# Set-up of a graph kernel: feature and weight loads, largest feature and scales moved ahead of the gathered codes

### What does this kernel compute?

```python
def reference(x, src, dst, ...):
    x = layernorm(x + L0(x, src, dst))   # 4 times: segment_sum(x[src], dst) / deg @ Wl.T + bl + x @ Wr.T, norm, relu
    x = layernorm(x + L1(x, src, dst))   # relu(segment_sum(x[src] @ W.T + b, dst) / counts)
    x = layernorm(x + L2(x, src, dst))   # attention over the edges, batch norms, two dense layers
    x = layernorm(x + L3(x, src, dst))   # relu((x + segment_sum(x[src], dst) / counts) @ W.T + b)
    return x
```

### Which lines change?

The diff touches only the set-up block. SyncE's queue starts the loads of x right behind the destination list and then waits for the codes; ScalarE's queue starts the loads of the weights right behind the source list, with the warm-up copy and its part of the code writes behind them. GpSimd does the all-reduce of the largest feature before the gathers. VectorE does the reduction over x ahead of its edge checks, then the bounds and the scales, and then all of `select` and `decode`. No instruction is added or taken away.

```diff
--- before.py
+++ after.py
@@ -271,11 +271,11 @@
                 @block.sync
                 def _(sp):
                     load_rows(sp, dst_rows, dst, dst_in)
-                    sp.wait_ge(code_ready, 1)
-                    sp.dma_start(code_d[:, 0:LANES].rearrange("(g r) p -> r g p", r=ROWS), code[:, :, :]).then_inc(code_out, 16)
                     x_tiles = x.rearrange("(t p) c -> p t c", p=TILE)
                     for rows in SPRAY:
                         sp.dma_start(xf[rows, :, :], x_tiles[rows, :, :]).then_inc(x_in, 16)
+                    sp.wait_ge(code_ready, 1)
+                    sp.dma_start(code_d[:, 0:LANES].rearrange("(g r) p -> r g p", r=ROWS), code[:, :, :]).then_inc(code_out, 16)
                     sp.wait_ge(dstN_ready, 1)
                     sp.dma_start(dstf_d, dstN[:, :]).then_inc(setup_out, 16)
                     sp.wait_ge(srci_ready, 1)
@@ -289,13 +289,6 @@
                 @block.scalar
                 def _(act):
                     load_rows(act, src_rows, src, src_in)
-                    act.wait_ge(warm_ready, 1)
-                    S.copy(warm[:, 0:1], warm[:, 1:2])
-                    act.wait_ge(code_ready, 1)
-                    act.dma_start(code_d[0:ROWS - 1, LANES:2 * LANES], code[1:ROWS, 0, :]).then_inc(code_out, 16)
-                    act.dma_start(code_d[ROWS - 1:CH - 1, LANES:2 * LANES].rearrange("(g r) p -> r g p", r=ROWS),
-                                  code[:, 1:ROWG, :]).then_inc(code_out, 16)
-
                     act.dma_start(w_raw[:, 0:4, :], Wl.rearrange("l o c -> o l c")).then_inc(w_in, 16)
                     act.dma_start(w_raw[:, 4:8, :], Wr.rearrange("l o c -> o l c")).then_inc(w_in, 16)
                     act.dma_start(w_raw[:, 8, :], W1g).then_inc(w_in, 16)
@@ -304,6 +297,12 @@
                                   ln_w.rearrange("l c -> (l c)").unsqueeze(0).to_broadcast([128, 4 * C])).then_inc(w_in, 16)
                     act.dma_start(lnb_all[:, :, :].rearrange("p l c -> p (l c)"),
                                   ln_b.rearrange("l c -> (l c)").unsqueeze(0).to_broadcast([128, 4 * C])).then_inc(w_in, 16)
+                    act.wait_ge(warm_ready, 1)
+                    S.copy(warm[:, 0:1], warm[:, 1:2])
+                    act.wait_ge(code_ready, 1)
+                    act.dma_start(code_d[0:ROWS - 1, LANES:2 * LANES], code[1:ROWS, 0, :]).then_inc(code_out, 16)
+                    act.dma_start(code_d[ROWS - 1:CH - 1, LANES:2 * LANES].rearrange("(g r) p -> r g p", r=ROWS),
+                                  code[:, 1:ROWG, :]).then_inc(code_out, 16)
 
                     act.wait_ge(edges_t, 1)
                     S.copy(dstN[:, 0:CH], ps[4][:, 0:CH]).then_inc(dstN_ready, 1)
@@ -339,15 +338,14 @@
                     iota(iota_kp[:, :, :].rearrange("p (s d) w -> p s d w", d=WN), [[1, NT], [NT, WN], [0, BATCH]], 0, 0)
                     iota(iota_tp[:, :, :], [[1, TILE], [0, BATCH]], 0, 0)
 
+                    pool.wait_ge(absmax_ready, 1)
+                    G.partition_all_reduce(absmax_r[:, :], absmax[:, :], 128,
+                                           bass.bass_isa.ReduceOp.absmax).then_inc(absmax_all, 1)
                     pool.wait_ge(code_out, 48)
                     pool.wait_ge(chunk0_ready, 1)
                     for j in range(WBLK):
                         G.indirect_dma_start(out=got[:, j, :], out_offset=None, in_=code_d[0:CH - 1, :],
                                              in_offset=bass.IndirectOffsetOnAxis(ap=chunk0[:, j:j + 1], axis=0)).then_inc(got_in[j], 16)
-
-                    pool.wait_ge(absmax_ready, 1)
-                    G.partition_all_reduce(absmax_r[:, :], absmax[:, :], 128,
-                                           bass.bass_isa.ReduceOp.absmax).then_inc(absmax_all, 1)
 
                 @block.vector
                 def _(dve):
@@ -382,6 +380,10 @@
                     dve.wait_ge(chunk0_counted, 1)
                     V.tensor_scalar(chunk0[:, :], ps[3][0:TILE, 0:WBLK], float(CH - 2), None, ALU.min).then_inc(chunk0_ready, 1)
 
+                    dve.wait_ge(x_in, 32)
+                    st.run(V.tensor_reduce(out=absmax[0:TILE, 0:1], in_=xf[:, :, :], axis=AX.XY, op=ALU.max,
+                                           apply_absolute_value=True))
+                    V.tensor_copy(absmax[:, 1:2], absmax[:, 0:1]).then_inc(absmax_ready, 1)
                     dve.wait_ge(limits_ready, 1)
                     dve.wait_ge(dstN_ready, 1)
                     by_group = lambda tile: tile.rearrange("p (g k) -> p g k", k=GRP)
@@ -397,48 +399,13 @@
                     st.done(V.tensor_scalar(edge_ok[:, 2:3], edge_ok[:, 0:1], 0.0, None, ALU.is_lt))
                     st.run(V.tensor_scalar(edge_ok[:, 3:4], edge_ok[:, 1:2], 0.0, None, ALU.is_ge))
                     st.done(V.tensor_tensor(edge_ok[:, 4:5], edge_ok[:, 2:3], edge_ok[:, 3:4], ALU.add))
-
-                    dve.wait_ge(x_in, 32)
-                    st.run(V.tensor_reduce(out=absmax[0:TILE, 0:1], in_=xf[:, :, :], axis=AX.XY, op=ALU.max,
-                                           apply_absolute_value=True))
-                    V.tensor_copy(absmax[:, 1:2], absmax[:, 0:1]).then_inc(absmax_ready, 1)
-
-                    def select(j):
-
-                        dve.wait_ge(got_in[j], 16)
-                        st.run(V.tensor_scalar(got[:, j, :], got[:, j, :], start_code[:, j:j + 1], 2.0 * WCODES, ALU.subtract, ALU.min))
-                        st.run(V.tensor_scalar(far[:, j, :], got[:, j, 0:LANES], 0.0, FAR, ALU.is_lt, ALU.mult))
-                        st.run(V.tensor_tensor(far[:, j, :], far[:, j, :], got[:, j, 0:LANES], ALU.add))
-                        V.scalar_tensor_tensor(sel[:, j, :], got[:, j, LANES:2 * LANES], -float(TILE), far[:, j, :],
-                                               ALU.max, ALU.min).then_inc(sel_ready, 1)
-
-                    def decode(cols, bank, hits):
-
-                        st.run(V.tensor_scalar(dec[:, cols], bank, -float(TILE // 2), 1.0 / TILE, ALU.add, ALU.mult))
-                        st.run(V.tensor_scalar(kint[:, cols], dec[:, cols], MAGIC, None, ALU.add))
-                        st.run(V.tensor_scalar(kcol[:, cols], kint[:, cols], -MAGIC, None, ALU.add))
-                        st.done(V.scalar_tensor_tensor(slcol[:, cols], kcol[:, cols], -float(TILE), bank, ALU.mult, ALU.add))
-                        st.run(V.tensor_scalar(dec[:, cols], kcol[:, cols], 0.0, None, ALU.is_ge))
-                        st.run(V.scalar_tensor_tensor(kint[:, cols], kcol[:, cols], float(WKEYS), dec[:, cols], ALU.is_lt, ALU.mult))
-                        st.done(V.tensor_reduce(out=hits, in_=kint[:, cols], axis=AX.X, op=ALU.add))
-
-                    for j in range(WBLK - 1):
-                        select(j)
-                    split = (WBLK - 1) * TILE
-                    dve.wait_ge(sel_turned, WBLK - 1)
-                    decode(slice(0, split), ps[6][:, 0:split], edge_ok[:, 6:7])
-                    select(WBLK - 1)
                     dve.wait_ge(w_in, 16 * 6)
                     for l in range(3):
                         st.done(V.tensor_reduce(out=bound[:, l:l + 1], in_=lnw_all[:, l, :], axis=AX.X, op=ALU.max,
                                                 apply_absolute_value=True))
                         st.done(V.tensor_reduce(out=bound[:, 4 + l:5 + l], in_=lnb_all[:, l, :], axis=AX.X, op=ALU.max,
                                                 apply_absolute_value=True))
-                    dve.wait_ge(sel_turned, WBLK)
-                    decode(slice(split, NW), ps[7][:, 0:TILE], edge_ok[:, 7:8])
                     st.wait()
-                    V.tensor_tensor(edge_ok[:, 5:6], edge_ok[:, 6:7], edge_ok[:, 7:8], ALU.add).then_inc(edge_ok_ready, 1)
-
                     st.run(V.tensor_scalar(reach[:, 0:3], bound[:, 0:3], LN_BOUND, None, ALU.mult))
                     st.run(V.tensor_tensor(reach[:, 4:7], reach[:, 0:3], bound[:, 4:7], ALU.add))
                     st.run(V.tensor_copy(bound[:, 1:4], reach[:, 4:7]))
@@ -450,9 +417,40 @@
                     st.run(V.memset(inv_alpha[:, 4:8], 1.0 / ALPHA_LN))
                     V.reciprocal(alpha[:, :], inv_alpha[:, :]).then_inc(alpha_ready, 1)
 
-                    st.done(V.memset(verdict[:, :], 0.0))
                     for l in range(5):
                         V.tensor_scalar(ident_a[:, l, :], ident[:, 0:TILE], inv_alpha[:, l:l + 1], None, ALU.mult)
+
+                    def select(j):
+
+                        dve.wait_ge(got_in[j], 16)
+                        st.run(V.tensor_scalar(got[:, j, :], got[:, j, :], start_code[:, j:j + 1], 2.0 * WCODES, ALU.subtract, ALU.min))
+                        st.run(V.tensor_scalar(far[:, j, :], got[:, j, 0:LANES], 0.0, FAR, ALU.is_lt, ALU.mult))
+                        st.run(V.tensor_tensor(far[:, j, :], far[:, j, :], got[:, j, 0:LANES], ALU.add))
```

(50 more changed lines are left out.)

### What does the profiler show before the change?

How to read it: one execution, slowest core, us unless ns; L and a number is a source line. 1 busy time by engine, 2 the same in 40 slices (tenths; PEclk the granted TensorE clock), 3 DMA queues, 4 the chain that set the end, 5 groups by cost and what they waited for, 6 DMA issues and landing times. The chain is left out here.

```text
span 1355.0 us, 18544 instructions
## 1 busy us (share of the span) xinstructions
PE 997.1 (74%) x6074; PEld 622.7 (46%) x6074; DVE 872.7 (64%) x2140; ACT 527.2 (39%) x1014; POOL 414.3 (31%) x516
## 2 busy tenths in 40 slices
PE   1389989999999997985555555566565566377994
PEld 1268845555556554455333333334343333255453
DVE  4879936734444466466477777778777777738233
ACT  1289912111111111013555655556556555344011
POOL 3000000000000000001477777777777777500000
PEclk9999999999999998997666667666667665679997
DMA  6000060000000000002533333333333333345100
GB/s 166 14 1 1 1 226 15 1 9 0 9 1 0 20 19 20 8 1 69 158 102 105 106 106 103 106 106 106 106 106 106 105 106 105 86 114 106 30 17 25
DMA packets 49794, 87.83 MB, mean 65 GB/s; under 512 B 12430, under 2 KB 35489, under 8 KB 49460
## 3 DMA queue, kind: packets, MB, share of 16 engines
q0 software_dynamic: 20608, 55.20, 14.2%
q1 hardware_dynamic: 26610, 29.96, 8.2%
q10 hardware_dynamic: 2492, 1.61, 0.5%
HBM read 70.74 MB, written 15.98 MB: 64 GB/s over the span
## 5 line engine op out<-in xcount | busy, mean ns | idle before, releaser
L1446 POOL DMA_INDIRECT counts_all<-kv_d,counts_all x416 | 395.9, 952 | 154.4 <-issue 145.8
L871 PE MATMUL bank<-counts_all,parts 125*128 (+2 forms) x2100 | 413.7, 356 | 27.7 <-DVE parts L1067 9.7
L871 PEld LDWEIGHTS bank<-counts_all,parts 125*128 125x128 f16 x2100 | 192.1, 98 | 233.8 <-issue 21.5
L1586 PE MATMUL bank<-counts_all 125*128 125x128 f16 x1230 | 132.9, 287 | 80.2 <-ACT counts_all L1652 79.5
L1332 POOL IOTA iota_n<- 128x256 f16 x1 | 0.3, 350 | 563.3 <-POOLq L855 563.3
L1586 PEld LDWEIGHTS bank<-counts_all 125*128 125x128 f16 x1230 | 109.1, 132 | 124.0 <-ACT counts_all L1652 123.8
L1575 PE MATMUL bank<-rel_rows,ident_h 104*128 104x512 f16 x104 | 57.9, 557 | 125.5 <-ACT away L1642 124.8
L1601 PE MATMUL bank<-counts_all,parts 128*128 128x272 f16 x615 | 139.0, 386 | 13.6 <-DVE counts_all L1494 11.5
L1516 DVE TENSOR_TENSOR counts_all<-counts_all,bank 128x512 f32<-128x512 f32 x104 | 71.5, 687 | 119.1 <-DMA counts_all<-kv_d,counts_all 119.1
L1003 DVE SCALAR_TENSOR_TENSOR shared<-bank,inv_alpha,inv_deg 128x500 f32<-128x500 f32 (+1 forms) x42 | 28.6, 681 | 147.2 <-PE bank L900 142.3
L670 PE MATMUL bank<-parts 128*125 128x125 f16 x625 | 102.7, 324 | 11.8 <-DVE parts L589 11.8
(11 more groups left out here) (241 smaller groups left out, 1217.6 us busy)
## 6 DMA issues: line engine op xcount, KB each, us to landing
counts_d<-counts_all SPq DMA_DIRECT2D x1, 6835.9 KB
counts_all<-kv_d,counts_all POOLq DMA_INDIRECT x416
counts_all<-counts_d SPq DMA_DIRECT2D x1, 6152.3 KB
kv_d<-counts_all SPq DMA_DIRECT2D x6, 448.0 KB
q_d<-counts_all SPq DMA_DIRECT2D x1, 1562.5 KB
x<-in_x SPq DMA_DIRECT2D x6, 250.0 KB
out<-z SPq DMA_DIRECT2D x6, 250.0 KB
inv_deg<-in_x SPq DMA_DIRECT2D x1, 1400.0 KB
```

What stands on the lines that cost most here:

```text
L871: last = T.matmul(agg_ps[p][:, 0:w], pin[:, s, part, :], counts[:, s, bass.ds(b * BLK, w)], start=(s + part == 0), stop=(s + part == NT))
L1446: G.indirect_dma_start(out=out_rows, out_offset=None, in_=table_d, in_offset=bass.IndirectOffsetOnAxis(ap=index, axis=0)).then_inc(signal, 16)
L1586: last = T.matmul(pick_ps[n % DEEP][:, k * C:(k + 1) * C], ohT[n % DEEP][:, tile - GTILES[n][0], k, :], Q[:, tile, part, :], start=(tile = ...
```

### How long did it take before?

| what | before |
|---|---|
| time, median of 3 runs (lowest to highest) | 1355.93 us (1353.52 to 1356.5) |
| the profiled execution's own time | 1356.92 us |
| its span | 1355.0 us, granted TensorE clock 0.827 |
| set-up block: first instruction of the next block on SyncE's queue | 52.32 us |
| DVE busy in the whole span | 872.7 us (64%) |
| PE busy in the whole span | 997.1 us (74%) |

### Faster or slower?

About level: a run takes 0.31% less time than it did.

| | before | after |
|---|---|---|
| time, median of 10 runs (lowest to highest) | 1356.01 us (1352.94 to 1357.25) | 1351.13 us (1349.39 to 1352.52) |
| the profiled execution's own time | 1356.92 us | 1351.82 us |
| its span | 1355.0 us | 1349.9 us |
| granted TensorE clock in it | 0.827 | 0.794 |
| first instruction of the next block on SyncE's queue | 52.32 us | 48.38 us |

The ratio is 0.9969, with a 95% interval of 0.9959 to 0.9979: the kernel became faster by 4.2 us (2.8 to 5.6). The medians of the two rows lie 4.9 us apart. 8.4 us had been forecast (1355.93 to 1347.5).

A forecast was written before the change was run, and what follows sets the result against it. VectorE, idle until x lands, was taken to bound the set-up block's second half. With x at about 18 us the block would end near 43.5 instead of 52.06, 8.5 us less: 1347.5 us, range 1343.5 to 1354.

The forecast's parts named there:

- what bounds the set-up: Set-up block, second half: VectorE idle until x lands at 30.09 us, then working almost without a gap; block ends at 52.06.
- the work behind x: Set-up block after x lands: largest feature, edge checks, bounds, scales, then selects and decodes (12.7 us); end near 43.5 us.
- when x lands: Set-up loads: 2.78 MB at 247 GB/s take 11.3 us, plus latency and sharing; x lands at about 18 us.
- a hole into which the loads could be moved: Set-up, 4 to 11 us: DMA engines busy for 5% only, so the loads of x and weights fit there.
- The rival: Set-up: all-reduce holds GpSimd some 14 us, gathers start about 36, time about 1362 us; slower by over 0.2%: 0.07.

### Why the forecast had the mechanism right and the size wrong

**The main cause.** The kernel became faster because the load of x begins at 2.42 us, behind the destination list, instead of at 11.62 us, behind the codes, and the weights at 3.63 instead of 12.25 us: VectorE starts on x at 22.21 us instead of 30.09, and the set-up block, which every engine must finish, gives way to the next one at 48.38 us instead of 52.32, 3.94 us earlier. Of this the earlier loads alone gave 2.26 us; the new order of work, which alone gave nothing, added the rest. The gain stayed at about half of the forecast because x landed 4.2 us later than forecast, held up by one DMA engine. Two transfers of 103 rows of 512 bytes each, the tails of the two edge lists, run through one of the sixteen DMA engines, and x's share on that engine queues among them: all but two of the 30 increments of x's semaphore had come by 17.31 us, the last at 22.18 us. With these two transfers cut into 96 and 7 rows, and nothing else changed, x landed at 17.05 us, the next block started at 43.33 us, and the kernel took 1347.92 us.

**Right: what bounds the set-up.** The forecast was that VectorE's wait for x and the work behind it set the block's end. Both kernels show it: VectorE stands idle until x has landed, and works most of the time afterwards (in the kernel after for 22.66 of the 25.91 us up to the block's end).

**Right: the work behind x.** The forecast put the end of the block 25.5 us behind x's landing (18 to 43.5). Measured were 22.21 to 48.12, which is 25.9 us; the selects and decodes took 13.2 us instead of 12.7. In the run with the tails cut it is 17.05 to 43.06, 26.0 us.

**Wrong: when x lands.** The forecast put it at about 18 us, from 2.78 MB at 247 GB/s and some microseconds of latency and sharing. It was 22.21 us. The step that failed was the reading of the stretch between 4 and 11 us as a hole into which the loads could be moved, because the DMA engines were busy for only 5% of it. A share of 5% is the mean of sixteen engines, and here it was the work of one: 200 rows one behind the other, 5.5 us of one engine. VectorE can start only when the last part of x is in; so the loads moved at 232 GB/s into the hole, and x's share on that engine came about 5 us behind the rest (22.18 against 17.31 us). The other parts of the term held: with the two tails spread x landed at 17.05 us, near the forecast 18. The 4.2 us on this term are most of the 4.6 us by which the set-up's gain (3.94 us) fell short of 8.5; the rest is the 0.4 us behind x.

**Not seen: what the loads do to the edge lists.** The same engine has to bring the tail of the source list, and with x's rows taking turns on it the list came at 13.66 instead of 10.08 us, so that the codes were written 3.6 us later. In the kernel after this was covered, since the gathers wait for x and the all-reduce anyway (26.94 us). With the loads moved and the work left in its old order the gathers waited for the codes until 26.21 us, and the next block started at 50.06.

**Loads and order together.** With the earlier loads alone the kernel took 1352.93 us and the next block started 2.26 us earlier than before; with the new order of VectorE's and GpSimd's work alone, the loads again behind the codes, it took 1356.35 us and the next block started 1.45 us later. Together they gave 3.94 us, more than the sum of 0.8 us: the order hides ScalarE's 2.96 us and the scales while the gathers run, but it also puts the gathers behind x. With early loads that costs 0.73 us (they start at 26.94 instead of 26.21), with late ones 13.21 us (32.25 instead of 19.04). These are set-up times of one profiled execution each; in the whole time the intervals of the full change (0.9959 to 0.9979) and of the earlier loads alone (0.9974 to 0.9993) overlap.

**The rival did not come.** The strongest way to a slower kernel was an all-reduce on GpSimd that holds the gathers up for some 14 us. It took 0.63 us, and the first gather began 0.92 us after its start. The price that the forecast gave this case, about 1362 us, does not follow from its own step: from the start of the last select to the block's end it is 5.1 us (43.01 to 48.12), so that a last select near 50 us would have ended the block near 55 and made the time about 1359 us.

**What stays open.** The ratio gives a gain of 4.2 us (2.8 to 5.6), and the set-ups of the two profiled executions differ by 3.94 us, so the set-up accounts for the gain within its interval. The two profiled executions end 5.1 us apart (spans of 1355.0 and 1349.9 us). Their distance wanders in the blocks behind, which the change does not touch: SyncE's queue is 3.6 us ahead at 170.51, 4.3 at 619.95, 6.3 at 1180.92 and 5.1 at 1278.80 us. No run isolates this.

### What carries over to other kernels?

A DMA share of about 0.06 over a stretch is not an idle memory system: look at the packets and ask whether they all run through one of the sixteen engines, and whether the load to be moved there will have to wait for that engine. Cut transfers so that they spread (96 and 7 rows instead of 103 here), the small tails too: x, queued behind such tails, waited some 5 us for one engine. When loads and the order of work are moved together, test each alone: here the order was worth something only behind the earlier loads.

### What was not expected of the hardware?

**Two small tails hold up a large load.** The two transfers of 103 rows, 105 KB (206 rows of 512 bytes) together, delayed a load of 1.6 MB by 5.16 us (22.21 us with them, 17.05 us with the same rows spread).

**GpSimd's all-reduce right behind the gathers waits.** With the loads moved and the old order kept, the last gather ended at 32.42 + 1.20 = 33.62 us, the largest feature had been ready since 26.28 us, and yet the all-reduce began only at 40.00, after 6.38 us in which nothing in the profile held it. In the kernel before this would have lain behind the wait for x. In the kernel after, where the gathers follow the all-reduce, the all-reduce began 0.29 us after VectorE's copy of its input had begun (25.73 to 26.02), and the first gather 0.29 us behind it. The Trainium skill, "GPSIMD Engine Reference", section "2.1 Instruction dispatch", says that the first call of a freshly loaded kernel costs about 6 µs with no instruction in the profile to show for it; the 6.38 us agree in size, but no run here shows that this is what they are.

**TensorE at half its clock cost the next block next to nothing.** The granted clock of the whole span is 0.827 in the profiled execution before and 0.794 in the one after. This is no effect of the change: of 21 later executions of the kernel before, 7 had a clock of 0.826 to 0.834 and 14 one of 0.783 to 0.798, with medians of 1355.81 and 1355.43 us. The windows view from 80 to 166 us, first of the kernel before (length, busy us of the engines, granted clock, DMA share, GB/s):

```profile
...
80.00:166.00 86.00, 85.98 (x528) 71.09 (x527) 85.97 (x262) 78.40 (x134) 0.00 (x0) 1.00 0.00 1
...
```

and of the kernel after:

```profile
...
80.00:166.00 86.00, 86.00 (x524) 70.92 (x524) 86.00 (x263) 78.13 (x133) 0.00 (x0) 0.52 0.01 1
...
```

The clock is 1.00 there before and 0.52 after, that is, mostly the lower of its two levels (1.2 of 2.4 GHz), and TensorE makes as many products, 528 and 524. From 56 to 80 us the clock had been 1.00 in both, with TensorE busy for 15.00 and 16.65 of the 24 us. The block that makes the edge counts takes 121.80 us before (52.32 to 174.12) and 122.13 us after (48.38 to 170.51); in the three other kernels measured (the tails spread, the order alone, the loads alone), with a clock of 0.50 to 0.54 from 80 to 166 us, it takes 121.43 to 122.22 us. So TensorE's clock does not set its pace. VectorE, busy for 85.97 and 86.00 of the 86 us, probably does, though TensorE too shows as busy all the time and no run tests it. A mean of the granted clock is thus no measure of the time of this kernel.
